# Draining the expert bias steps before the gating of a chunk instead of after it

## What was changed

In the chunk loop the drain of up to 3 queue steps is called ahead of `tail_b(s, c - 1)` and ahead of the update of `ffn_done_c`. So at c = 1 `ffn_done_c` is still -1, at c = 2 it is 0, at c = 3 it is 1. Nothing else differs.

```diff
                 if c < CPS - 1:
                     scores_part(s, c + 1)
                 if c > 0 and stage >= 3:
+                    if stage >= 4:
+                        ffn_drain(s, limit=3)
                     tail_b(s, c - 1)
                     ffn_done_c[0] = c - 1
-                    if stage >= 4:
-                        ffn_drain(s, limit=3)
             if stage >= 3:
                 tail_chunk(s, CPS - 1, prev_attn_evs)
                 tail_b(s, CPS - 1)
```

## What the kernel has to compute

```python
q = phi(x @ Wq.T + bq); k = phi(x @ Wk.T + bk); v = x @ Wv.T + bv
# per chunk of 128 tokens, S and z carried from chunk to chunk
scores = where(tril, qi @ ki.T, 0)
num = scores @ vi + qi @ S
den = sum(qi * (cumsum(ki) + z))
out = num / den;  S = S + ki.T @ vi;  z = z + sum(ki)
x = layernorm(x + out @ Wo.T + bo)
gates = softmax(x @ gate_w.T + gate_b)
top_gates, top_idx = top_k(gates, 2)
expert_out = x @ expert_w[e].T + expert_b[e]          # for all 8 experts
x = layernorm(x + sum over the 2 chosen of top_gate * expert_out)
```

## Where the time went without the edit

| | |
|---|---|
| time, median of 2 runs | 2958.1 us (2869.37 and 3046.83) |
| profiled execution | 2877.11 us, span of the slowest core 2875.6 us |
| spans of the 8 cores | 2857.8 to 2875.6 us |
| mean granted TensorE clock | 0.778 to 0.782 |
| PE busy | 1874.4 us (65%) |
| DVE busy | 998.9 us (35%) |
| ACT busy | 542.9 us (19%) |
| chain that ended last | PE 57%, DVE 15%, DMA 10%, ACT 9% |
| expert matmuls (line 912) | 930.1 us busy, 28% of the chain |

### Its profile

How to read it: one execution, slowest core, us unless ns; L and a number is a source line. 1 busy time by engine, 2 the same in 40 slices (tenths; PEclk the granted TensorE clock), 3 DMA queues, 4 the chain that set the end, 5 groups by cost and what they waited for, 6 DMA issues and landing times.

```text
span 2875.6 us, 26563 instructions; the slowest of 8 cores (2857.8 to 2875.6 us)
## 1 busy us (share of the span) xinstructions
PE 1874.4 (65%) x10144; PEld 901.0 (31%) x10144; DVE 998.9 (35%) x1456; ACT 542.9 (19%) x686; POOL 142.9 (5%) x265
## 2 busy tenths in 40 slices
PE   1244365664599457974499546984489645994496
PEld 0023222232244223432244322442234322442242
DVE  0114232243233533344233432334233432334333
ACT  1222201132103220132102220032201221032200
POOL 1000000000000000000000000000000000000000
PEclk8675578885699668986699757995599756995698
DMA  6662146530144203440134202441133302441130
GB/s 163 190 194 77 48 164 228 185 143 15 59 143 150 81 8 117 147 157 20 59 118 162 95 8 92 143 154 52 43 133 120 137 9 88 137 150 58 37 117 30
DMA packets 63346, 303.93 MB, mean 106 GB/s; under 512 B 8172, under 2 KB 8428, under 8 KB 43766
## 3 DMA queue, kind: packets, MB, share of 16 engines
q1 hardware_dynamic: 34326, 163.80, 17.5%
q0 software_dynamic: 28896, 138.43, 13.0%
HBM read 260.26 MB, written 41.94 MB: 105 GB/s over the span
## 4 chain that ended last, share of the span: by engine, by line
PE 57%; DVE 15%; DMA 10%; ACT 9%; issue 7%; DVEq 1%; POOL 0%; ACTq 0%; SPq 0%; POOLq 0%
PE q L912 28%; PE q L381 7%; PE q L744 6%; DMA wb<-ewT 4%; PE q L436 4%; DMA xtl<-xT 3%; PE q L750 2%; PE q L442 2%; PE q L562 2%; ACT L835 1%; DVE S_f L634 1%; DVE x1f L764 1%; DVE x1f L897 1%; ACT x1t_bf L815 1%; ACT attnTb L735 1%
## 5 line engine op out<-in xcount | busy, mean ns | idle before, releaser
L912 PE MATMUL q<-wb,x1t_bf 128*128 128x512 bf16 x4096 | 930.1, 391 | 119.5 <-DVE x1f L926 62.1
L912 PEld LDWEIGHTS q<-wb,x1t_bf 128*128 128x128 bf16 x4096 | 408.7, 100 | 640.2 <-issue 184.5
L926 DVE SCALAR_TENSOR_TENSOR x1f<-q,w_all,x1f 128x1024 f32<-128x1024 f32 x256 | 327.9, 1283 | 477.8 <-PE q L912 477.8
L381 PE MATMUL q<-xt_bf,wb 128*128 128x512 bf16 x1024 | 237.0, 391 | 127.6 <-ACT etmp L409 79.5
L744 PE MATMUL q<-wb,attnTb 128*128 128x512 bf16 x512 | 180.2, 530 | 42.5 <-ACT attnTb L735 42.5
L404 ACT ACTIVATE etmp<-q,bqc_s 128x512 f32<-128x512 f32 x64 | 44.8, 700 | 785.6 <-PE q L381 785.6
L381 PEld LDWEIGHTS q<-xt_bf,wb 128*128 128x128 bf16 x1024 | 101.9, 100 | 257.6 <-issue 144.7
L562 PE MATMUL q<-qt_bf,ktz 128*128 128x128 bf16 x512 | 55.3, 289 | 162.9 <-DVE qtz L540 142.7
L197 POOL DMA_DIRECT2D wb<-escr x126 | 67.2, 533 | 1652.4 <-PE q L912 888.5
L764 DVE TENSOR_TENSOR x1f<-q,x0c 128x1024 f32<-128x1024 f32 x32 | 39.2, 1224 | 296.4 <-PE q L750 296.4
L805 PE MATMUL q<-id_bf,x1c_bf 128*128 128x128 bf16 x256 | 32.7, 307 | 148.1 <-ACT x1c_bf L798 148.1
(11 more groups left out here) (84 smaller groups left out, 1619.9 us busy)
## 6 DMA issues: line engine op xcount, KB each, us to landing
wb<-escr SPq DMA_DIRECT2D x70, 1024.0 KB, 5.0
wb<-escr POOLq DMA_DIRECT2D x70, 1024.0 KB, 7.1
wb<-ewT SPq DMA_DIRECT2D x16, 2048.0 KB
escr<-wb SPq DMA_DIRECT2D x12, 2048.0 KB, 9.1
xtl<-xT POOLq DMA_DIRECT2D x64, 256.0 KB, 3.1
x0c<-x POOLq DMA_DIRECT2D x32, 512.0 KB, 4.5
out<-osb POOLq DMA_DIRECT2D x32, 512.0 KB, 2.9
wb<-escr SPq DMA_DIRECT2D x56, 256.0 KB, 3.0
```

What stands on the lines that cost most here:

```text
L381: fn = lambda e, src=src, k=k, f=f: e.matmul(quad[2 + (f % 4) // 2][:, ((f % 4) % 2) * 512:((f % 4) % 2 + 1) * 512], src[:, k * 1024 + f * ...
L912: fn = lambda e, src=src, k=k, c=c, qi=qi, hh=hh: e.matmul(quad[qi][:, hh * 512:(hh + 1) * 512], x1t_bf[:, c * 1024 + k * 128: c * 1024 + ...
L926: e.scalar_tensor_tensor(x1f[:, c * 1024:(c + 1) * 1024], quad[qi][:], w_all[:, c * 8 + e_i: c * 8 + e_i + 1], x1f[:, c * 1024:(c + 1) * 1 ...
```

## Expected

The prediction took a chain of latencies, not matmul throughput, to bound the chunk loop. About -6 us over seven superchunks and some -3 us in the last made about -9 us of 2870 to 2877: 2865 us, range 2840 to 2890.

## Measured

Run time stayed within half a per cent, down by 0.32%.

The changed kernel took 2865.09 us in the median, the kernel before 2875.76 us in the same comparison: a ratio of 0.9968, 95% interval [0.9955, 0.9982], so 0.3% faster. In about three of ten executions of either kernel one die or both were granted a lower clock and took longer (up to 3107 us, and one of the two behind the 2958.1 us of the table before); the medians hold them, the ratio leaves them out. The profiled execution spans 2867.3 us on its slowest core (2875.6 before); the spans of the eight cores are 2845.5 to 2867.3 us.

What follows compares the result with a forecast made beforehand.

Steps and rivals of the forecast that it cites:

- The wait in the loop: Chunk loop: three bias steps per superchunk, each 2.49 us between a chunk's gating and PE's next work, about 7.5 us saved.
- The bias step of the first chunk in quad 0: Chunk loop: transposes of line 805 wait for b0's add on DVE behind the masks, about 3.1 us lost per superchunk.
- The bias step of the second chunk: Chunk loop: b1 uses quad 1 and meets a PE that idles for the cast, so it is free.
- The moved expert step: Full drain: expert step 0 waits for b2's add; its 16 matmuls lengthen the fast stretch at 0.22 us each, 3.5 us.
- Seven superchunks at -0.9 us: Per superchunk -7.5 + 3.1 + 3.5 = -0.9 us; over seven superchunks about -6 us.
- The last superchunk: Last superchunk: its full drain has no casts of a next block, so it gains some 3 us.
- The first superchunk: First superchunk: waits for weights from HBM and gains nothing.
- The strongest way to slower: Restart after full drain: longer PE idle keeps clock low, 4.6 us in each of seven superchunks, about 2900 us; slower 0.04.
- the three large terms of the steady superchunk: Per superchunk: -7.5 us loop waits, +3.1 us b0 in quad 0, +3.5 us moved expert step.

## Afterwards

### Why the prediction was right

The forecast was 2865 us, from 9 us gained; 2865.09 us and a ratio of 0.9968 (9 us of 2876) were measured. That the time agrees to 0.1 us is chance: the interval of the ratio alone spans 5 to 13 us.

**The main cause.** The new order takes 2.49 us out of the chunk loop three times in each superchunk and hands nearly all of these 7.5 us back at two places. Some 3 us go in the loop, where the bias step of the first chunk now holds the PSUM quad (one of the kernel's four PSUM buffers of 128x1024 fp32) that the next transposes need. Another 3.4 us go at the full drain, where the queued expert steps are issued. The bias step of the third chunk, which the new order no longer issues in the loop, moves there and holds PSUM quad 0 until DVE has finished the next block's casts. So it keeps the first expert step (16 matmuls) out of a gap of 15 us in which PE is idle. With this one bias step put back into the loop, the rest unchanged, the kernel took 2832.27 us, ratio 0.9867 [0.9816, 0.9917]: 29 us below the changed kernel by the ratios (0.9968 - 0.9867, of 2876 us).

**The wait in the loop, forecast 2.49 us three times, 7.5 us.** Right: the time from the start of the gating's last matmul to the state matmuls behind it fell from 3.28 us (1366.48 - 1363.20) to 0.79 us (1338.80 - 1338.01).

**The bias step of the first chunk in quad 0, forecast 3.1 us lost.** Right: 2.95 us, of which 1.93 us are PE's wait for the add, which stands on DVE behind the masking of the scores. With both bias steps of the loop in quad 1 that wait was gone, the first gating came 2.2 us closer to the second, and the kernel took 2851.58 us, ratio 0.9943 [0.9916, 0.997]; that interval overlaps the changed kernel's, so it is the trace that shows this term. The bias step of the second chunk was free, as forecast. Together the loop shortened by 4.4 us in the mean (-2.42 - 2.97 + 1.01), the forecast 7.5 - 3.1; in two of its three parts 0.4 to 0.5 us were off, in opposite directions.

**The moved expert step, forecast 3.5 us.** Right: from the last gating to the next projection the changed kernel took 3.39 us more; with the third bias step back in the loop, 3.48 us less again.

**Seven superchunks at -0.9 us.** Right in sign, small in effect: the mean period moved by -0.46 us. The forecast sum would be 3.39 - 4.38 = -0.99 us by the measured parts; the missing 0.53 us lie between first scores and first gating, where both kernels execute the same instructions. There PE's idle time is the same (33.96 and 33.95 us in the mean) and its busy time rose from 21.42 to 21.96 us, so the same matmuls ran slower: the granted clock while PE was busy fell from 0.67 to 0.65. The sum itself is loose here: it counts seven superchunks at -0.9 us, the first among them, and then says that the first gains nothing; six would give -5.4 us and, with the last, 8.4 us in all instead of 9.

**The last superchunk, forecast 3 us gained.** The tail after the last gating grew by 2.3 us and the loop before it shortened by 4.4 us: 2.1 us gained. Why the tail grew by more than was summed was not tried.

**The first superchunk, forecast to gain nothing because it waits for weights.** By the traces this step was wrong. Its loop shortened by 6.2 us in the changed kernel. With the new order in the first superchunk alone 6.1 us were gained in its loop and 3.0 us given back up to the last gating of the next (medians of the cores; ratio 0.9985, [0.9969, 1.0001]). The trace of the kernel before shows a way in which such a gain can be kept in part: the cast of expert weights that frees the landing buffer for the next load waits for the loop's own output projection (DVE of core 1):

```profile
322.31 2.29 DVE L260 CAST wb<-wb 128x4096 bf16<-128x4096 f32 x1 [10.20 <-PE q L750]
```

So an earlier loop also starts the following loads earlier. That is read from the trace and was not tried alone; and as the timed interval reaches 1, the 3 us kept (1.4 us in the mean of the cores) rest on one trace.

**The strongest way to slower, a clock that stays low longer after the longer idle.** It didn't happen. The idle ahead of the restart grew from about 8 to 13 us (medians of the cores in five of the superchunks; in the fourth from 9.8 to 14.8), and yet the first expert step behind the restart took 5.4 to 6.0 us before and 5.2 to 6.1 us in the changed kernel, and every later one some 3.45 us in both. On core 2 the granted clock in the first 8 us behind the restart was 0.63 before and 0.69 in the changed kernel, and 1.00 from there on in both:

```profile
1439.20:1447.20 8.00, 7.99 (x24) 3.06 (x25) 2.34 (x2) 0.00 (x0) 0.00 (x0) 0.63 0.01 2
1447.20:1470.00 22.80, 22.80 (x108) 10.33 (x106) 7.70 (x6) 0.00 (x0) 1.07 (x2) 1.00 0.36 126
```

```profile
1408.90:1416.90 8.00, 7.98 (x26) 3.11 (x27) 2.08 (x2) 0.00 (x0) 0.00 (x0) 0.69 0.00 0
1416.90:1440.00 23.10, 23.10 (x109) 10.49 (x107) 8.39 (x7) 0.00 (x0) 0.85 (x2) 1.00 0.25 92
```

(The columns are from:to, length, busy time of PE, PEld, DVE, ACT and POOL with their counts, granted clock, DMA share, GB/s.)

So the mechanism was right: the three large terms of the steady superchunk were each within 0.2 us of what was measured. The total was right in part by luck. In the mean of the cores 11.6 us were gained. Divided as the forecast divides them, each superchunk up to the first gating of the next, they are 4.0 us in the first superchunk (forecast nothing), 4.2 us in the next six together (forecast 5.4) and 2.2 us in the last (forecast 3); the other 1.2 us lie ahead of the first gating, where nothing was changed. The part that was forecast too low made up for the parts forecast too high.

### What to carry to other kernels

When a step is issued a little earlier, look for the step that now falls off the end of the loop, and for what holds the buffer it takes there; here moving all three bias steps of the loop ahead of a gating was worth 1.3%, and letting one of them fall out of the loop left 0.3%. In a kernel that is written in fixed order, a short add behind a run of casts that wait for loads comes as late as the loads (here 15 us after its matmuls were issued), and so does everything that needs its PSUM quad. In a loop like this one, in which PE is often idle, changes of a microsecond per turn did not simply add up, since the granted clock gave or took as much: read them stage by stage, in means over all turns and cores.

### What the runs showed that was not expected

Of the 48 periods (six on each core) of the kernel before, 40 lie within 0.5 us of 327.7 and 8 near 331.0; of those of the changed kernel 38 lie near 327.7, 5 near 331.0 and 3 near 324.4, although the parts of a period differ by 3 us in two places. With 0.86 us of PE work added to each superchunk of the changed kernel the mean period moved by 0.06 us. The stretch with identical instructions from first scores to first gating took 58.2 to 60.6 us. What differs there is the granted clock, seen best in 16 output projection matmuls of the same superchunk and core, before and changed:

```profile
1302.55 4.90 PE L744 MATMUL q<-wb,attnTb 128*128 128x512 bf16 x16 [1.68 <-ACT attnTb L735]
```

```profile
1274.77 6.55 PE L744 MATMUL q<-wb,attnTb 128*128 128x512 bf16 x16 [1.68 <-ACT attnTb L735]
```

The windows of these stretches, core 2, before and changed (from:to, length, busy time of PE, PEld, DVE, ACT, POOL, granted clock, DMA share, GB/s):

```profile
1302.50:1307.50 5.00, 4.95 (x17) 1.92 (x18) 0.00 (x0) 0.00 (x0) 0.00 (x0) 0.73 0.00 0
```

```profile
1274.70:1281.30 6.60, 6.53 (x17) 2.22 (x17) 0.00 (x0) 0.00 (x0) 0.00 (x0) 0.54 0.00 0
```

At 0.54 nearly all of the stretch ran at the lower level, 1.2 GHz; at 0.73 the higher one, 2.4 GHz, came in on the way. From the first scores of the superchunk up to there PE did the same in both, the same instructions, with the same waits to within 0.01 us but for one (14.08 and 13.39 us, ahead of the first numerator matmuls, line 678). The Trainium skill, TensorE: Matmul & The Clock Gate, section "What's actually happening", says that the monitor behind this clock runs freely and does not start over with the kernel, so that the point at which the clock changes depends on where in its cycle the first matmul falls. The two rows agree with that; no run here shows the monitor itself, and why whole periods gather at 324.4, 327.7 and 331.0 us stays open.
